# A two-block vision kernel: the experts' tiles gathered through a table of places, 39 of them, and the convolution's channels contracted as 128 and 64 rows

## The chip, the core and the metric

The kernel runs on one core of a Trainium2 chip. The metric is device time in microseconds, the median of several runs; the kernel before takes 1309.79 us (1309.52 to 1310.66, three runs).

## The reference, cut to what matters

The input is (8, 192, 16, 16): eight images, 192 channels, 256 tokens each. Four stages follow each other, each added to the residual: delta-rule attention, a mixture of 8 experts (two per token), a deformable 3x3 convolution with batch norm and GELU, and a second mixture. The change touches the second and the third:

```python
# experts, C = 192, H = 768, NE = 8, K = 2
router_probs = softmax(einsum('btc,ce->bte', x, w_gate))
top_p, top_i = top_k(router_probs, K); top_p = top_p / sum(top_p)
h = gelu(x @ wf[top_i]); o = sum_k top_p[k] * (h[k] @ wp[top_i[k]])

# deformable convolution
offset = clip(conv(x, off_w, off_b), -4, 4); mask = 2 * sigmoid(conv(x, mask_w, mask_b))
# each of 9 taps samples x bilinearly at its place plus offset, times mask
y[b, o, p] = sum_{c, tap} w[o, c, tap] * sampled[b, c, tap, p] + bias[o]
```

## The kernel before

All data is float32. Every stage is a block in which the five engines run their own programs; semaphores order them, and a barrier stands between stages. The order of work on an engine is written out by hand. `steps` and `pairs` unroll the first and the last turns of a loop and run the rest in a hardware loop of two.

**Routing** (`route_experts`, line 700). For each of 8 batches VectorE normalizes two tiles of 128 tokens (L114 in a helper), with a power on GpSimd between (L133). TensorE transposes them (`step`, L783 to 789), ScalarE copies them out (L775), and TensorE multiplies with the gate (L793): transposes and logits of one batch, then those of the next. VectorE then picks two experts per token and works out for every pair (token, expert) a place in a list sorted by expert, each expert's part rounded up to tiles of 128 (L823 to 869, `pos`). GpSimd scatters the rows into that list in DRAM, `f["list"]`, with 32 indirect DMAs (L766); the list was set to zero before (L750). SP loads the experts' weights and those of the convolution (L752 to 755).

**Expert tiles** (`expert_tiles`, line 878). 40 tiles of 128 rows, the most that the rounding can need (`NTI = 2 * NT + NE`). SP loads tile i (L911) when the transposes of tile i-2 have read its buffer; TensorE transposes it (L943), multiplies with its expert's first weight (L952), ScalarE applies GELU, TensorE transposes (L961) and multiplies back (L969), VectorE copies, GpSimd stores the tile to `f["back"]` (L919).

**Convolution** (`deform_conv`, line 1009). For each batch GpSimd gathers the experts' results (L1060), VectorE adds them and normalizes (`norm`, L1192), TensorE transposes into two halves of 96 channels (`channel_major`, L1121), and multiplies them for offsets and masks (`offsets`, L1129, on a padded copy `tP`) and for the taps (`taps`, L1139: 2 tiles of tokens x 4 quarters of 432 columns x 2 halves of channels; each product is two passes for float32). ScalarE copies the taps out (L1100). From the offsets VectorE makes bilinear sampling matrices (`matrices`, L1209), TensorE transposes them (`turn`, L1152, through three PSUM banks `pM`, copied by VectorE and ScalarE in turn) and multiplies them with the taps (`sample`, L1163); VectorE adds the bias (L1238). The order on TensorE is: transposes of b+1, turn of b, offsets of b+1, sample of b, taps of b+1. On VectorE it is: copies of the turn, result of b, matrices of b+1, norm of b+2.

Of the kernel before, what the change touches and what calls it, by code (L numbers as in the profile page):

```python
# [18 lines left out]
ds = bass.ds  # L19
# [14 lines left out]
NTI = 2 * NT + NE  # L34
# [665 lines left out]
def route_experts(nc, io, k, f, cw, s_cw):  # L700


    with ExitStack() as ctx:
# [7 lines left out]
        zero = p.sb("zero", [P, C])  # L711
# [24 lines left out]
        (s_c, s_one1, s_z, s_zd, s_stat, s_mv, s_ve, s_rstd, s_tn, s_tt, s_tc, s_lg, s_mx, s_sh, s_ex, s_top, s_den, s_idx, s_idf, s_rec,  # L736
         s_gate, s_one, s_both, s_cnt, s_cum, s_cmp, s_tl, s_tb, s_cmt, s_tef, s_te, s_pl, s_plb, s_sel, s_posf, s_pos, s_sc) = p.sems(
            "c one1 z zd stat mv ve rstd tn tt tc lg mx sh ex top den idx idf rec gate one both cnt cum cmp tl tb cmt tef te pl plb sel "
            "posf pos sc")
# [17 lines left out]
        @block.gpsimd  # L757
        def _(g):
            g.memset(zero[:], 0.0).then_inc(s_z, 1)
            steps(g, B, lambda b, x: rstd(g, b, w[x], k["mhalf"], s_ve, s_rstd))  # L760
            g.wait_ge(s_zd, 16)
            g.wait_ge(s_tn, 2 * B)
            g.wait_ge(s_pos, 1)
            for t in range(NT):
                for j in range(2):
                    g.indirect_dma_start(f["list"], bass.IndirectOffsetOnAxis(ap=f["pos"][:, t, j:j + 1], axis=0), tn[:, t, :], None,  # L766
                                         bounds_check=NTI * P - 1).then_inc(s_sc, 16)
            g.wait_ge(s_sc, 16 * 2 * NT)

        @block.scalar  # L770
        def _(act):
            def step(b, x):
                act.wait_ge(s_tt, b + 1)
                since(act, s_lg, b - 1)
                nc.scalar.copy(tC[x][:], pC[x][:]).then_inc(s_tc, 1)  # L775

            steps(act, B, step)
            act.wait_ge(s_sh, 1)
            nc.scalar.activation(ex[:], ex[:], ACT.Exp).then_inc(s_ex, 1)

        @block.tensor
        def _(pe):
            def step(b, x):  # L783
# [5 lines left out]
                last.then_inc(s_tt, 1)  # L789
                pe.wait_ge(s_tc, b + 1)  # L790
# [5 lines left out]

            pe.wait_ge(s_c, 16 * 5)
            for b in range(B):
                step(b, b % 2)
# [4 lines left out]
            pe.matmul(pN[:, 0:NT * NE], ones[:], both[:].rearrange("p t e -> p (t e)"), start=True, stop=True).then_inc(s_cnt, 1)  # L804

        @block.vector
        def _(v):
# [61 lines left out]
            v.tensor_copy(f["pos"][:], posf[:]).then_inc(s_pos, 1)  # L869

# [4 lines left out]
            v.tensor_copy(f["expert"][:], tef[0:1, :]).then_inc(s_te, 1)  # L875


def expert_tiles(nc, io, k, f):
# [3 lines left out]
    with ExitStack() as ctx:  # L882
# [15 lines left out]
        def pairs(eng, step):  # L898

            step(0, 0)  # L900
            with eng.Fori(0, NTI // 2 - 2) as c:
                step(2 * c + 1, 1)
                step(2 * c + 2, 0)
            for i in range(NTI - 3, NTI):
                step(i, i % 2)

        @block.sync
        def _(sp):
            def load(i, x):
                since(sp, s_tx, i - 1)  # L910
                sp.dma_start(xs[x][:], f["list"][ds(i * P, P), :]).then_inc(s_ld[x], 16)  # L911

            steps(sp, NTI, load)

        @block.gpsimd
        def _(g):
            def store(i, x):
                g.wait_ge(s_ys, i + 1)
                g.dma_start(f["back"][ds(i * P, P), :], ys[x][:]).then_inc(s_st[x], 16)  # L919

            steps(g, NTI, store)
            for x in range(2):
                g.wait_ge(s_st[x], 16 * NTI // 2)

        @block.scalar
        def _(act):
# [5 lines left out]
            steps(act, NTI, step)  # L932
# [76 lines left out]
def deform_conv(nc, io, k, y, f, cw, s_cw):  # L1009
# [6 lines left out]
    with ExitStack() as ctx:  # L1016
# [5 lines left out]
        tC = p.sb("tC", [HC, 2, L])  # L1022
        tP = p.sb("tP", [HC, 2, PADW, PADW])
# [7 lines left out]
        pC = p.ps("pC", [HC, 2, L])  # L1031
# [44 lines left out]

        HALF = len(lots) // 2

        @block.scalar
        def _(act):  # L1080
            def tokens(b):
                act.wait_ge(s_tt, b + 1)
                since(act, s_k, 8 * b)
                nc.scalar.copy(tC[:], pC[:]).then_inc(s_tc, 1)
                since(act, s_of, b)
                nc.scalar.copy(tP[:, :, 1:1 + SIDE, 1:1 + SIDE], pC[:].rearrange("p h (y x) -> p h y x", y=SIDE)).then_inc(s_tp, 1)

            def offsets(b):
# [31 lines left out]
        def _(pe):  # L1120
            def channel_major(b):  # L1121
                since(pe, s_tp, b)
                pe.wait_ge(s_tn, 2 * b + 2)
                for t in range(TPB):
                    for h in range(2):
                        last = pe.transpose(pC[:, h, t * P:(t + 1) * P], tn[:, t, h * HC:(h + 1) * HC], k["ident"][:])
# [12 lines left out]
            def taps(b):  # L1139
# [4 lines left out]
                for t in range(TPB):  # L1144
                    for q in range(4):
                        since(pe, s_yk, 8 * b + 4 * t + q - 1)
                        for h in range(2):
                            last = pe.matmul(pK[q % 2][:, 0:QK], tC[:, h, t * P:(t + 1) * P], wd[:, h, q * QK:(q + 1) * QK],  # L1148
                                             start=h == 0, stop=h == 1)
                        last.then_inc(s_k, 1)  # L1150
# [12 lines left out]
            def sample(b):  # L1163
                pe.wait_ge(s_yk, 8 * b + 8)
# [938 lines left out]
```

## Time and profile before

| What | Value |
|---|---|
| median of three runs | 1309.79 us |
| the profiled execution | 1307.08 us, span 1305.4 us |
| TensorE passes | 994.8 us busy, 76% of the span |
| VectorE, ScalarE, GpSimd | 612.4, 403.9 and 160.3 us busy |
| mean granted TensorE clock | 0.87 |
| read from and written to HBM | 24.75 and 12.58 MB |

Times in the rows are microseconds from the start of the span. A row of the timeline has the start, the length, the engine, the line of the kernel, the operation, output <- inputs by the program's names, the shape and the count of instructions merged in it; in brackets stands how long the engine was idle before and what ended that. PE is TensorE's passes, PEld its weight loads, DVE VectorE, ACT ScalarE, POOL GpSimd, SP SyncE; a q behind the name is the engine's sequencer. The lengths of passes are modelled, so the distance of their starts says more. A granted clock of 1.0 is 2.4 GHz, one of 0.5 is 1.2 GHz.

### The profile page before, as it was taken

To read this page: it belongs to the slowest core of one execution; us is meant where nothing else is said; L and a number is where in the kernel's file an instruction comes from. 1 tells how busy PE (TensorE), PEld (TensorE's weight loads), DVE (VectorE), ACT (ScalarE), POOL (GpSimd) and SP (SyncE) were. 2 spreads that over 40 slices of the span, in tenths; PEclk is the share of its full clock that TensorE was granted. 3 is DMA by queue.
4 is the path that set the end of the run, shared out by engine and by line. 5 is a ranking of instruction groups with operands and counts; after the bars stand their busy time and mean duration, and the time that the engine had idled before them with its cause. 6 is when DMAs were issued, how large, how long until landed. Compare 5 with 4: busy or idle time off the path is not lost. (4 is left out here: it accounts for less than half of the span.)

```text
span 1305.4 us, 31977 instructions
## 1 busy us (share of the span) xinstructions
PE 994.8 (76%) x12650; PEld 780.7 (60%) x12651; DVE 612.4 (47%) x1344; ACT 403.9 (31%) x717; POOL 160.3 (12%) x178
## 2 busy tenths in 40 slices
PE   7847417776504999999759999999824289999997
PEld 5637416765402777777527777777723267777775
DVE  5644678996400232232244444443278544444433
ACT  3434326772100111111022222222221044555553
POOL 0000002442072100000041111100012000000000
PEclk9977757998555999999969999999955599999999
DMA  2111100003951110111010000000011000000000
GB/s 63 31 18 18 14 0 2 0 0 96 289 151 40 36 36 30 36 36 30 25 37 13 13 13 12 12 0 0 7 53 40 6 1 1 7 7 6 11 8 13
DMA packets 52229, 39.60 MB, mean 30 GB/s; under 512 B 31089, under 2 KB 47217, under 8 KB 51857
## 3 DMA queue, kind: packets, MB, share of 16 engines
q1 hardware_dynamic: 47186, 28.69, 8.3%
q0 software_dynamic: 4992, 10.23, 2.5%
q8 instruction: 32, 0.52, 0.2%
q14 instruction: 19, 0.16, 0.0%
HBM read 24.75 MB, written 12.58 MB: 29 GB/s over the span
## 5 line engine op out<-in xcount | busy, mean ns | idle before, releaser
L952 PE MATMUL et_pH<-ffn_wf,et_xT 96*128 x320 | 117.3, 511 | 3.8 <-DVE et_xT L992 0.6
L1665 PE MATMUL mx_pF<-mx_yC,all_w 97*128 97x256 f32 x384 | 97.6, 403 | 1.4 <-ACT mx_yC L1579 0.8
L1170 PE MATMUL dc_pY<-dc_yk,dc_sm 128*128 128x192 f32 x576 | 95.7, 328 | 0.7 <-ACT dc_sm L1109 0.7
L1170 PEld LDWEIGHTS dc_pY<-dc_yk,dc_sm 128*128 128x128 f32 x576 | 93.4, 190 | 3.8 <-issue 3.8
L1148 PE MATMUL dc_pK<-conv_wd,dc_tC 96*128 96x432 f32 x256 | 94.8, 529 | 0.0
L930 ACT ACTIVATE et_hid<-et_pH 128x768 f32<-128x768 f32 x40 | 32.4, 811 | 200.5 <-PE et_pH L952 200.5
L1880 DVE TENSOR_REDUCE mx_nmz<-mx_pS 128x8 f32<-128x2048 f32 x24 | 55.0, 2293 | 83.4 <-PE mx_pS L1710 83.3
L1000 DVE COPY et_ys<-et_pO 128x192 f32<-128x192 f32 x40 | 14.3, 358 | 157.7 <-PE et_pO L969 157.7
L1665 PEld LDWEIGHTS mx_pF<-mx_yC,all_w 97*128 97x128 f32 x384 | 73.3, 198 | 23.6 <-issue 8.8
L969 PEld LDWEIGHTS et_pO<-ffn_wp,et_hT 128*128 128x128 f32 x480 | 80.2, 190 | 11.7 <-issue 1.4
L952 PEld LDWEIGHTS et_pH<-ffn_wf,et_xT 96*128 96x128 f32 x320 | 59.3, 195 | 46.3 <-issue 15.7
L969 PE MATMUL et_pO<-ffn_wp,et_hT 128*128 x480 | 84.7, 326 | 1.1 <-DVE et_hT L997 1.1
L1148 PEld LDWEIGHTS dc_pK<-conv_wd,dc_tC 96*128 96x128 f32 x256 | 48.1, 190 | 41.3 <-issue 41.3
L382 POOL TENSOR_TENSOR dc_nMp<-delta_nM,all_bp 96x768 f32<-96x768 f32 x16 | 40.0, 2501 | 197.5 <-SPq L525 135.4
L943 PE MATMUL et_pX<-all_ident,et_xs 128*96 128x128 f32 x80 | 15.8, 280 | 56.3 <-DMA et_xs<-tokens_by_expert 56.3
L1606 ACT ACTIVATE mx_pe<-mx_pS 128x1024 f32<-128x1024 f32 x48 | 46.5, 1021 | 33.8 <-PE mx_pS L1726 33.6
L1238 DVE TENSOR_TENSOR conv_y<-dc_pY,conv_pb 128x384 f32<-128x384 f32 (+1 forms) x8 | 4.5, 558 | 109.6 <-PE dc_pY L1170 109.6
L1100 ACT COPY dc_yk<-dc_pK 128x432 f32<-128x432 f32 x64 | 33.2, 518 | 61.9 <-PE dc_pK L1148 61.9
L919 POOL DMA_DIRECT2D outputs_by_expert<-et_ys x40 | 21.7, 542 | 224.0 <-DVE et_ys L1000 224.0
L943 PEld LDWEIGHTS et_pX<-all_ident,et_xs 128*96 128x96 f32 x80 | 10.2, 129 | 58.7 <-issue 57.3
L992 DVE COPY et_xT<-et_pX 96x256 f32<-96x256 f32 x40 | 16.4, 410 | 54.9 <-PE et_pX L943 54.9
L997 DVE COPY et_hT<-et_pT 128x768 f32<-128x768 f32 x40 | 38.3, 957 | 7.3 <-PE et_pT L961 5.5
(273 smaller groups left out, 1901.7 us busy)
## 6 DMA issues: line engine op xcount, KB each, us to landing
ffn_wf<-in_wf SPq DMA_DIRECT2D x8, 576.0 KB, 17.0
ffn_wp<-in_wp SPq DMA_DIRECT2D x8, 576.0 KB, 17.0
tokens_by_expert<-re_zero SPq DMA_DIRECT2D x1, 3840.0 KB, 14.7
et_xs<-tokens_by_expert SPq DMA_DIRECT2D x40, 96.0 KB, 1.9
outputs_by_expert<-et_ys POOLq DMA_DIRECT2D x40, 96.0 KB, 1.9
dp_xs<-in_x SPq DMA_DIRECT2D x8, 192.0 KB, 2.6
delta_V<-delta_Vt SPq DMA_DIRECT2D x96, 16.0 KB
out<-mx_yo SPq DMA_DIRECT2D x8, 192.0 KB, 2.1
```

The lines of the kernel that those rows point to most:

```text
L382: return eng.tensor_tensor(out[:].rearrange("p g (h i) -> p g h i", h=blocks), bcast(src, 2, blocks), bcast(mask[:].rearrange("p (h i) -> ...
L930: nc.scalar.activation(hid[:].rearrange("p (a c) -> p a c", a=2), pH[:, :, 0:HW], ACT.Gelu_apprx_tanh).then_inc(s_gl, 1)
L943: last = pe.transpose(x3[:, h, :], xs[x][:, h * HC:(h + 1) * HC], k["ident"][:])
L952: last = pe.matmul(pH[:, a, 0:HW], xT[x][:, h, :], f["wf"][:, h, ds(e, 1), a * HW:(a + 1) * HW].rearrange("p e c -> p (e c)"), start=h == ...
L969: last = pe.matmul(pO[x][:, 0:C], hT[:, j // 3, j % 3, :], f["wp"][:, ds(e, 1), j, :].rearrange("p e c -> p (e c)"), start=j == 0, stop=j ...
L997: v.tensor_copy(hT[:], pT[:, :, 0:3, :]).then_inc(s_ht, 1)
L1100: nc.scalar.copy(yk[:, t, q * QK:(q + 1) * QK], pK[q % 2][:, 0:QK]).then_inc(s_yk, 1)
L1148: last = pe.matmul(pK[q % 2][:, 0:QK], tC[:, h, t * P:(t + 1) * P], wd[:, h, q * QK:(q + 1) * QK], start=h == 0, stop=h == 1)
L1170: last = pe.matmul(y3[:, t, :], sm[:, q, t * P:(t + 1) * P], yk[:, q % 2, (q // 2) * C:(q // 2 + 1) * C], start=q == 0, stop=q == NK - 1)
L1606: last = nc.scalar.activation(pe_[:, 2 * a:2 * a + 2, :, :], pS[:, 2 * a:2 * a + 2, :, :], ACT.Exp)
L1665: last = pe.matmul(bank[:, a, :], w1[:, h, col + a * P:col + (a + 1) * P], yC[x][:, h, :], start=h == 0, stop=h == 1)
L1880: v.tensor_reduce(nmz[:, :, :, 0].rearrange("p t q -> p q t"), pS[:], AXX, ALU.max, negate=True).then_inc(s_nm, 1)
```

## The change

It has two parts. In the routing, the tokens are stored once in their own order (`tok`), by GpSimd, batch by batch. From the places VectorE makes two tables of ones and zeros for each of the 32 columns of pairs: which tile the place is in (`ish`, times the token's number) and which row (`isl`). TensorE multiplies them, summed over all columns, even and odd ones into rows 0 to 38 and 64 to 102 of a bank; one more product adds the halves and transposes them into a table that tells for each row of each tile which token stands there (`slot`). The tiles are gathered from `tok` through that table by GpSimd, and stored by SP; there are 39 of them. In the router TensorE's transposes go one batch ahead of its logits.

In the convolution the channels are split as 128 and 64. The 64 rest channels of both tiles of tokens are packed into the upper and the lower half of one tile, with their weights twice, and multiplied one after the other on rows 0 to 63 and 64 to 127; the taps go by quarters first, on four banks, two of which are the turn's. The norm of batch b+2 goes ahead of the result of b on VectorE. The diff, cut:

```diff
-NTI = 2 * NT + NE
+NTI = 2 * NT + NE - 1
+HI = 64
@@ route_experts, SP
-            sp.wait_ge(s_z, 1)
-            sp.dma_start(f["list"].rearrange("(t p) c -> p t c", p=P), bcast(zero[:], 1, NTI)).then_inc(s_zd, 16)
+            for dst, name in ((low, "low"), (ident2, "ident2"), (number, "number")):
+                sp.dma_start(dst[:], io[name]).then_inc(s_hn, 16)
@@ route_experts, GpSimd
-            steps(g, B, lambda b, x: rstd(g, b, w[x], k["mhalf"], s_ve, s_rstd))
-            ...
-                    g.indirect_dma_start(f["list"], bass.IndirectOffsetOnAxis(ap=f["pos"][:, t, j:j + 1], axis=0), tn[:, t, :], None,
-                                         bounds_check=NTI * P - 1).then_inc(s_sc, 16)
+            def step(b, x):
+                rstd(g, b, w[x], k["mhalf"], s_ve, s_rstd)
+                g.wait_ge(s_tn, 2 * b + 2)
+                g.dma_start(f["tok"][ds(b * TPB * P, TPB * P), :].rearrange("(t p) c -> p t c", p=P),
+                            tn[:, ds(2 * b, 2), :]).then_inc(s_tok, 16)
+            steps(g, B, step)
+            g.wait_ge(s_tok, 16 * B)
@@ route_experts, ScalarE
+            for q in range(2):
+                nc.scalar.copy(owner[HI * q:HI * q + NTI, :], pI[HI * q:HI * q + NTI, :]).then_inc(s_ow, 1)
@@ route_experts, TensorE
             for b in range(B):
-                step(b, b % 2)
+                if b + 1 < B:
+                    channel_major(b + 1, (b + 1) % 2)
+                logits(b, b % 2)
...
+            for n in range(2 * NT):
+                q, quarter = n % 2, n // (NT // 2)
+                pe.wait_ge(s_isl, quarter + 1)
+                pe.wait_ge(s_ish, 2)
+                last = pe.matmul(pI[HI * q:HI * q + NTI, :], ish[:, n, :], isl[:, n, :], start=n < 2, stop=n >= 2 * NT - 2)
+            last.then_inc(s_in, 1)
+            pe.wait_ge(s_ow, 2)
+            pe.matmul(pS[:], owner[:], ident2[:], start=True, stop=True).then_inc(s_sl, 1)
@@ route_experts, VectorE
+            v.tensor_scalar(cut[:, 0, :], pos, P - 1, None, ALU.bitwise_and).then_inc(s_cut, 1)
+            v.tensor_scalar(cut[:, 1, :], pos, 7, None, ALU.logical_shift_right).then_inc(s_cut, 1)
+            v.tensor_copy(cuf[:], cut[:]).then_inc(s_cuf, 1)
+            v.tensor_tensor(ish[:], bcast(tnum[:], 1, 2 * NT), bcast(cuf[:, 1, :], 2, NTI), ALU.is_equal).then_inc(s_ish, 1)
+            v.tensor_tensor(ish4, ish4, bcast(number[:], 2, 2 * NTI), ALU.mult).then_inc(s_ish, 1)
+            for n in range(4):
+                part = slice(n * NT // 2, (n + 1) * NT // 2)
+                v.tensor_tensor(isl[:, part, :], bcast(low[:], 1, NT // 2), bcast(cuf[:, 0, part], 2, P), ALU.is_equal).then_inc(s_isl, 1)
...
+            v.wait_ge(s_sl, 1)
+            v.tensor_copy(f["slot"][:], pS[:])
@@ expert_tiles: SP now stores as GpSimd did before; GpSimd
+            for i in range(NTI):
+                x = i % 2
+                if i >= 2:
+                    g.wait_ge(s_tx, i - 1)
+                    g.wait_ge(s_ld[x], 16 * (i // 2))
+                g.indirect_dma_start(xs[x][:], None, f["tok"], bass.IndirectOffsetOnAxis(ap=f["slot"][:, i:i + 1], axis=0),
+                                     bounds_check=NT * P - 1).then_inc(s_ld[x], 16)
@@ deform_conv, ScalarE
-                nc.scalar.copy(tC[:], pC[:]).then_inc(s_tc, 1)
+                nc.scalar.copy(tC[:], pC[:, 0:3, :]).then_inc(s_tc, 1)
...
+                for h, rows in enumerate((P, P // 2)):
+                    last = nc.scalar.copy(tP[0:rows, h, 1:1 + SIDE, 1:1 + SIDE], ...)
@@ deform_conv, TensorE
-                    for h in range(2):
-                        last = pe.transpose(pC[:, h, t * P:(t + 1) * P], tn[:, t, h * HC:(h + 1) * HC], k["ident"][:])
+                    pe.transpose(pC[:, t, :], tn[:, t, 0:P], k["ident"][:])
+                pe.transpose(pC[:, 2, :], tn[:, 1, C - P:C], k["ident"][:])
+                for t in range(TPB):
+                    last = pe.transpose(pC[0:C - P, 2 + t, :], tn[:, t, P:C], k["ident"][:])
...
+                for q in range(4):
+                    cols = slice(q * QK, (q + 1) * QK)
+                    if q > 1:
+                        pe.wait_ge(s_yk, 8 * b + 2 * q - 2)
+                    for t in range(TPB):
+                        pe.matmul(bank(q, t), tC[:, t, :], wd[:, 0, cols], start=True, stop=False)
+                    for t in range(TPB):
+                        rows = slice(t * P // 2, (t + 1) * P // 2)
+                        pe.matmul(bank(q, t), tC[rows, 2, :], wd[rows, 1, cols], start=False, stop=True).then_inc(s_k, 1)
             def turn(b):
+                pe.wait_ge(s_yk, 8 * b + 8)
...
             def sample(b):
-                pe.wait_ge(s_yk, 8 * b + 8)
@@ deform_conv, VectorE, step
+                if exists(b + 2, B):
+                    norm(b + 2, x)
                 v.wait_ge(s_y, b + 1)
                 v.tensor_tensor(y[:, ds(2 * b, 2), :], y3, bcast(pb[:], 1, TPB), ALU.add).then_inc(s_out, 1)
                 if exists(b + 1, B):
                     matrices(b + 1)
-                if exists(b + 2, B):
-                    norm(b + 2, x)
@@ layouts: rest_once for the offsets' weights, rest_twice for the taps'
+def rest_once(w):
+    w = np.asarray(w).reshape(C, -1)
+    return np.stack([w[0:P], np.pad(w[P:C], ((0, 2 * P - C), (0, 0)))], axis=1)
+def rest_twice(w):
+    w = np.asarray(w).reshape(C, -1)
+    return np.stack([w[0:P], np.tile(w[P:C], (2, 1))], axis=1)
```

`bank(q, t)` is `pK[t]` for even quarters and `pM[t]` for odd ones.

## Rows read from the trace of the kernel before

**Rows 1.** Busy time by stage: stretch, length, five engines, clock, DMA share, GB/s

```profile
314.00:346.00 32.00, 22.54 (x96) 18.86 (x96) 13.46 (x66) 5.93 (x9) 5.99 (x9) 0.51 0.94 275
...
360.00:407.00 47.00, 0.00 (x0) 0.00 (x0) 0.89 (x3) 0.01 (x1) 31.39 (x32) 0.50 0.40 119
...
666.00:931.50 265.50, 253.26 (x1472) 189.40 (x1472) 115.34 (x213) 69.30 (x137) 29.73 (x31) 0.99 0.03 9
```

**Rows 2.** Timeline of the router, from 314 to 346 us

```profile
316.63 9.78 SPq L752 DMA_DIRECT2D ffn_wf<-in_wf  x1
...
320.96 1.07 PE L788 MATMUL re_pC<-all_ident,re_tn 128*96 128x128 f32 x4
...
322.35 0.67 DVE L114 TENSOR_SCALAR re_tn<-all_X,re_mv,re_rs  x2
322.42 0.69 POOL L133 TENSOR_TENSOR re_rs<-re_ve,all_mhalf 128x2 f32<-128x2 f32 x1 [1.46 <-DVE re_ve L107]
...
322.70 1.88 PE L793 MATMUL re_pG<-re_wg,re_tC 96*128 96x8 f32 x8 [0.67 <-ACT re_tC L775]
...
345.75 0.29 DVE L823 TENSOR_REDUCE re_mx<-re_pG 128x16 f32<-128x128 f32 x1 [15.70 <-PE re_pG L793]
```

**Rows 3.** Timeline around the places and the first tile, 358 to 410 us

```profile
358.83 0.42 DVE L865 TENSOR_TENSOR re_sel<-re_one,re_place 128x256 f32<-128x256 f32 x1
...
359.74 0.18 DVE L869 CAST conv_pos<-re_posf 128x32 uint32<-128x32 f32 x1
...
406.98 3.23 SPq L911 DMA_DIRECT2D et_xs<-tokens_by_expert  x3
...
409.05 0.64 PE L943 MATMUL et_pX<-all_ident,et_xs 128*96 128x128 f32 x2 [56.34 <-DMA et_xs<-tokens_by_expert]
```

**Rows 4.** The list's tile: count, min/median/max ns, first and last start

```profile
L766 POOL DMA_INDIRECT tokens_by_expert<-re_tn,conv_pos x32: 969/973/1232, 361.0 to 400.9; - x32
```

**Rows 5.** Instructions of the stage ends, by line: GpSimd's drains, ns and start

```profile
L703 POOLq DRAIN x1: 2667/2667/2667, 403.4 to 403.4; - x1
...
L882 POOLq DRAIN x1: 3325/3325/3325, 649.1 to 649.1; - x1
```

**Rows 6.** Stores of the tiles (ns), and landing of the convolution's 32 gathers

```profile
L919 POOL DMA_DIRECT2D outputs_by_expert<-et_ys x40: 539/539/610, 424.5 to 647.0; - x40
...
DMA to landing us min/median/max: 2.6/2.7/2.8
```

**Rows 7.** Timeline of the tiles: first weight's passes of tiles 2 and 39

```profile
424.63 2.84 PE L952 MATMUL et_pH<-ffn_wf,et_xT 96*128 x8
...
637.49 2.84 PE L952 MATMUL et_pH<-ffn_wf,et_xT 96*128 x8
```

**Rows 8.** Timeline of the convolution: batch 0's end, then one in the middle

```profile
687.67 0.61 PE L1126 MATMUL dc_pC<-all_ident,dc_tn 128*96 128x128 f32 x4 [1.69 <-DVE dc_tn L114]
...
772.04 0.56 DVE L1238 TENSOR_TENSOR conv_y<-dc_pY,conv_pb 128x384 f32 x1 [13.95 <-PE dc_pY L1170]
772.09 11.85 PE L1148 MATMUL dc_pK<-conv_wd,dc_tC 96*128 96x432 f32 x32
...
775.83 5.03 DVE L1228 TENSOR_TENSOR dc_smp<-dc_hat 128x2304 f32<-128x2304 f32 x2
...
783.97 0.52 ACT L1100 COPY dc_yk<-dc_pK 128x432 f32<-128x432 f32 x1 [0.93 <-PE dc_pK L1148]
...
785.12 0.64 PE L1126 MATMUL dc_pC<-all_ident,dc_tn 128*96 128x128 f32 x4 [1.19 <-DVE dc_tn L114]
785.60 4.60 PE L1160 MATMUL dc_pM<-all_ident,dc_smp 128*128 128x128 f32 x36
```

**Rows 9.** Timeline of the second mixture: 32-row groups, 32-column groups, whole array

```profile
1107.01 1.15 PE L1710 MATMUL mx_pS<-mx_kT,mx_qT 32*128 32x256 f32 x16
1108.08 1.07 PE L1735 MATMUL mx_pN<-mx_pe,mx_vs 128*32 128x256 f32 x16
1109.09 2.00 PE L1665 MATMUL mx_pF<-mx_yC,all_w 97*128 97x256 f32 x8
```

More of the change, by code:

```diff
@@ L758, in _ @@
         def _(g):
[L759 to L768 removed]
+            g.memset(owner[:], 0.0).then_inc(s_z, 1)
+            def step(b, x):
[5 more added lines that the diff above has]
+            g.wait_ge(s_tok, 16 * B)
         @block.scalar
@@ L789, in step, with logits @@
                 last.then_inc(s_tt, 1)
+            def logits(b, x):
                 pe.wait_ge(s_tc, b + 1)
@@ L900, in pairs @@
             step(0, 0)
-            with eng.Fori(0, NTI // 2 - 2) as c:
+            n = (NTI - 3) // 2
+            with eng.Fori(0, n) as c:
                 step(2 * c + 1, 1)
                 step(2 * c + 2, 0)
-            for i in range(NTI - 3, NTI):
+            for i in range(2 * n + 1, NTI):
                 step(i, i % 2)
@@ L908, in _, with store @@
         def _(sp):
[L909 to L913, printed above, removed]
+            def store(i, x):
+                sp.wait_ge(s_ys, i + 1)
+                sp.dma_start(f["back"][ds(i * P, P), :], ys[x][:]).then_inc(s_st[x], 16)
+            pairs(sp, store)
+            for x in range(2):
+                sp.wait_ge(s_st[x], 16 * ((NTI + 1 - x) // 2))
         @block.gpsimd
         def _(g):
[L917 to L923, printed above, removed]
+            for i in range(NTI):
[5 more added lines that the diff above has]
+                                     bounds_check=NT * P - 1).then_inc(s_ld[x], 16)
         @block.scalar
@@ L930, in step @@
                 nc.scalar.activation(hid[:].rearrange("p (a c) -> p a c", a=2), pH[:, :, 0:HW], ACT.Gelu_apprx_tanh).then_inc(s_gl, 1)
-            steps(act, NTI, step)
+            pairs(act, step)
         @block.tensor
@@ L1075, in turned, with bank @@
             return pM[n % 3][:, 0:len(blocks), :], sm[:, blocks[0]:blocks[-1] + 1, t * P:(t + 1) * P]
+        def bank(q, t):
+            return (pM[t][:].rearrange("p a c -> p (a c)") if q % 2 else pK[t][:])[:, 0:QK]
         HALF = len(lots) // 2
@@ L1083, in tokens @@
                 since(act, s_k, 8 * b)
-                nc.scalar.copy(tC[:], pC[:]).then_inc(s_tc, 1)
+                nc.scalar.copy(tC[:], pC[:, 0:3, :]).then_inc(s_tc, 1)
                 since(act, s_of, b)
-                nc.scalar.copy(tP[:, :, 1:1 + SIDE, 1:1 + SIDE], pC[:].rearrange("p h (y x) -> p h y x", y=SIDE)).then_inc(s_tp, 1)
+                for h, rows in enumerate((P, P // 2)):
+                    last = nc.scalar.copy(tP[0:rows, h, 1:1 + SIDE, 1:1 + SIDE],
+                                          pC[0:rows, 2 * h:2 * h + 2, :].rearrange("p a (y x) -> p (a y) x", x=SIDE))
+                last.then_inc(s_tp, 1)
             def offsets(b):
@@ L1143, in taps @@
                 last.then_inc(s_ot, 1)
[L1144 to L1150, printed above, removed]
+                for q in range(4):
+                    cols = slice(q * QK, (q + 1) * QK)
[3 more added lines that the diff above has]
+                        pe.matmul(bank(q, t), tC[:, t, :], wd[:, 0, cols], start=True, stop=False)
+                    for t in range(TPB):
+                        rows = slice(t * P // 2, (t + 1) * P // 2)
+                        pe.matmul(bank(q, t), tC[rows, 2, :], wd[rows, 1, cols], start=False, stop=True).then_inc(s_k, 1)
             def turn(b):
+                pe.wait_ge(s_yk, 8 * b + 8)
                 for n, (t, m) in enumerate(lots):
@@ L2053, in layouts @@
     io.update({
-        "wom": np.pad(halves(om.transpose(1, 2, 3, 0).reshape(C, TAPS * OM)).reshape(HC, 2, TAPS, OM),
+        "wom": np.pad(rest_once(om.transpose(1, 2, 3, 0).reshape(C, TAPS * OM)).reshape(P, 2, TAPS, OM),
                       ((0, 0), (0, 0), (0, 0), (0, OMP - OM))),
@@ L2057, in layouts @@
         "sum4": np.tile(np.eye(OMP, dtype=np.float32)[:, :OM], (P // OMP, 1)),
-        "wd": halves(f["L1_conv_proj_w"].reshape(C, C, TAPS).transpose(1, 2, 0)),
+        "wd": rest_twice(f["L1_conv_proj_w"].reshape(C, C, TAPS).transpose(1, 2, 0)),
         "pb": rows(f["L1_conv_proj_b"]),
```

51 lines of the change are left out of this document (36 added, 15 removed).

## The prediction

> **What bounds the kernel now.** I read the table by stage first, then the timeline of the stages that the diff touches. Three stretches matter [rows 1]. From 314 to 346 us the router's TensorE work runs at the lower clock (0.51 of full speed, so 1.2 GHz). From 360 to 407 us TensorE, VectorE and ScalarE do next to nothing while GpSimd is busy 31 of 47 us. From 666 to 931 us TensorE is busy 253 of 265 us, and between 407 and 649 the expert tiles follow each other every 5.75 us [rows 7]. So the second stretch is a hole that one queue makes, and the tiles and the convolution end with TensorE's own passes and its waits.
>
> In the first two stretches one chain is to be seen. Each batch has four transposes (1.07 us), a copy, then eight logit passes (1.88 us); VectorE gets the logits at 345.75 [rows 2] and has the places cast at 359.92 (359.74 + 0.18) [rows 3]. Then GpSimd issues 32 scatters, 361.0 to 400.9, one per 1.29 us [rows 4]. Its drain follows at 403.4 and takes 2.67 us [rows 5]; the barrier takes from 406.1 to 406.98, the first tile's load is issued, and TensorE starts at 409.05 [rows 3]. There are two such drains: the second, 3.33 us, stands between the last store and the convolution [rows 5].
>
> **The change part by part.** All sums are against the profiled execution: 1307.1 us, with a span of 1305.4. The runs shown have their median at 1309.8, 2.7 above it; a difference worked out here is taken off the median.
>
> *Router, up to the places.* The transposes of batch b+1 now go ahead of the logits of batch b, so the copy between them is hidden. Twelve passes of 0.217 us (from the row of eight: (1.88 - 0.36)/7, with 0.36 for the tail of the last) give 2.6 us a batch in place of 3.5 (six pitches between the logits of batch 1, 322.70, and those of batch 7, which end near 345.6) [rows 2]. VectorE's rows must keep up: GpSimd now also issues a store per batch, between two of its powers, and the power feeds VectorE's next rows. That loop is the normalization 0.67, the power 0.69 [rows 2], a store of 0.54 to 1.08 (0.54 is a store of 128 rows [rows 6]; here there are 256), and three handovers of about 0.25, an estimate: together 2.65 to 3.2. I take 2.8, so this loop sets the pace. The first rows stand at 316.7, the last at 316.7 + 7 x 2.8 = 336.3, and after transposes 1.1, copy 0.7 and logits 1.9 VectorE starts at 340.0 in place of 345.75. Places at 354.1. Ends of the start: 338.6 and 342.8.
>
> *The table of places instead of the scatter.* Removed: 361.0 to 406.1 on the path, and the store of zeros. Added on VectorE: three small operations, 0.6 together; two over 32 x 39 = 1248 elements and four over 8 x 128 = 1024. A row of 256 elements takes 0.42 [rows 3], one of 2304 takes 2.52 (half of 5.03) [rows 8], so 1.02 ns an element: 1.43 twice, then 1.2 each. The first quarter is ready at 354.1 + 0.6 + 2.9 + 1.2 = 358.8, the last at 362.4. TensorE then has 32 products of two passes over 128 columns; at the lower clock a pass is 0.217. Even and odd ones go to different column groups. The trace has such groups side by side: after 1108.08, 16 passes of 256 columns on four column groups take 1.01 us [rows 9], where one pass takes 0.216 (below). So 16 x 2 x 0.217 = 6.9 us, to 365.8; in turn it would be 13.9. I take the lower, the nearer row, and keep 7 us for the range. Two copies by ScalarE 0.6, one product 0.8, VectorE's copy 0.2, handovers 0.4, all estimates from the rows of copies and passes above: 367.8. The operations for the expert numbers lie beside TensorE's. GpSimd drains behind VectorE's work; without that cover it is the 2.67 again.
>
> *The first gather.* Barrier 0.9, GpSimd's lag before an indirect DMA 1.1 (359.92 to 361.0), and 2.7 to landing, the median of the convolution's 32 gathers [rows 6], in place of 2.1 for a plain load (406.98 to 409.05): TensorE starts at 367.8 + 4.7 = 372.5, 36.5 us earlier. The weights are no new wait: the DMA engines' share is 0.94 in the router [rows 1], and 3840 KB of zeros make room for 1536 KB of stores.
>
> *The tiles.* Their pitch is (637.49 - 424.63)/37 = 5.75 us [rows 7]; one tile fewer is 5.75 less. GpSimd's gather of tile i is queued behind the transposes of tile i-2, which come two pitches (11.5 us) before those of tile i; 1.1 + 2.7 fits. Stores move to SP, which has nothing else to do. GpSimd's last gather lies some ten us before the end of the tiles, and so does the drain of 3.33: 3.3 less.
>
> *The convolution.* A batch in the middle [rows 8]: taps 772.09 to 783.94, transposes at 785.12 after a wait of 1.19 for the normalized rows, the turn at 785.60. A pass of 432 columns is (11.85 - 0.53)/31 = 0.365 (0.53 for the tail), so one of 256 is 0.216. Before: 32 passes, 11.7. Now 16 whole ones and 16 over 64 rows, in pairs on different halves of the array: 24 x 0.365 = 8.8 if a pair goes side by side. No row has 64-row groups; the nearest has 32-row groups, 16 passes in 1.07 us, four at a time [rows 9]. But changing to and from such groups isn't free: from 1107.01 to 1108.08 stands 1.07 where four rounds are 0.86, then 1.01 where they are 0.86. That is 0.15 to 0.21 a change; I take 0.18. Seven changes within the taps are 1.26: 10.0 instead of 11.7, 1.7 less. The Trainium skill (TensorEngine Tiling (Array Packing), Tiling Modes, Key Properties) says that changing the tiling mode, not merely the tile, drains the engine; that rule speaks against a change that alternates twice in each quarter, and the trace agrees (0.15 to 0.21). By that page's theoretical speedup alone (up to two times at 64 rows) nothing of the 2.9 would be lost; this is the first rival.
>
> The wait of 1.19 goes, because normalizing batch b+2 moves ahead of VectorE's wait for the result, which is 13.95 us long (772.04) [rows 8]. In its place the turn waits for the last two copies of the taps, as the odd quarters use its banks: 2 x 0.52 + 0.15 = 1.2 after the taps, in place of 785.60 - 783.94 = 1.66. So 0.45 less, 2.1 a batch. The sampling matrices end 8.8 us after the taps start (775.83 + 5.03), before 10.0 + 1.2: VectorE is no new bound. This holds for batches 1 to 6: 12.7. Batch 0 gains nothing: its next transposes wait 1.69 at 687.67 for a normalization that stays behind the matrices; one more copy and transpose cost 0.3. Batch 7 has no transposes beside the copies: +0.4. Sum 12.8. Ends: with changes at nothing 21.6, at twice my value 4.
>
> *Sum.* 36.5 + 5.75 + 3.3 + 12.8 = 58.3. 1307.1 - 58.3 = 1248.8 for a profiled run, 1251.5 against the median.
>
> **The rivals.** *Pairs without a price.* If the next mode's weights load under the running pass, the convolution gives 21.6: 1243. Against it: the two changes above; for it: no row has halves. *Pairs in turn.* If the halves don't pass side by side, the change doesn't do what it says: 32 passes and the changes, 1.3 more a batch less 0.45, and 2.5 in the last, a loss of 7.7: 1272. Against it: four 32-row groups do run together. *Stores hold up GpSimd.* SP's first weight load took 9.78 us to issue into full queues [rows 2]. If GpSimd's stores meet the same, its powers and VectorE's rows wait behind them: 10 to 16 us, 1261 to 1268. For it: the engines are full from 316 us on; against: a store has only 256 rows, on another queue. The Trainium skill (DMA: Bandwidth & Descriptors, Issuing engines are not separate DMA queues) says that transfers of all issuing engines share the same 16 DMA engines and interleave; by that rule a store lands late, for which nobody here waits, and no row shows whether its issue stalls. *Column groups in turn:* +7, 1259. *Gathers pace the tiles*, slower than before: the loop turns to the gathers once one takes more than 11.5 us from its release to landing. At 16 us the pitch is 8.0 and 38 tiles lose 85: 1337; past 1309.8 it goes from 14.6 us on. That needs four times 1.1 + 2.7, and the 32 gathers of before land within 2.6 to 2.8 [rows 6].
>
> **How the numbers follow.** Forecast as summed 0.52; pairs without a price 0.15; stores hold up 0.15; column groups in turn 0.07; pairs in turn 0.08; gathers pace 0.03. The predicted time is the first's, 1251. Its own unknowns (1.4 us down or 2.8 up in the router, 4 to 21.6 in the convolution) reach from 1241 to 1263, and the stores and the column groups to 1268; I say 1240 to 1269, which leaves out the pairs in turn and the gathers, 0.11. About 0.2% is what a measurement of this kernel tells from no change. Faster by more than that 0.96, within it 0.01, slower 0.03.
>
> **What would show it.** In the profile after: no indirect DMAs between the places and the tiles, and the first tile's transposes near 372; logits ready near 340; the 32 products within 7 us; a tile pitch still 5.75 with no wait for gathers; no drain of GpSimd last at the end of the tiles; taps of about 10 us with about 0.2 lost at each change (8.8 us for the first rival, 13 for the second), and the turn waiting some 0.5 for the copies behind the transposes. The prediction is wrong if the router's pitch exceeds 3.2 us, if the clock in a stretch differs, or if VectorE's matrices end after the taps.

## The result, and the profile after

The kernel after takes 1252.7 us (median of four runs, 1249.4 to 1256.5) beside 1309.65 for the kernel before: a ratio of 0.955 with a 95% interval of 0.951 to 0.959. The prediction was 1251. A second series of six runs of the same kernel gave 1251.42, ratio 0.9565 (0.9535 to 0.9596). The profiled execution took 1249.98 us, span 1248.3.

Where the 57.1 us between the two spans lie is read from the starts that bound each stage:

| Stretch | before | after | gained | forecast |
|---|---|---|---|---|
| start to the router's first load | 313.87 | 315.58 | -1.7 | 0 |
| to VectorE's first row of the logits | 31.88 | 28.42 | 3.5 | 5.75 |
| to the cast of the places | 13.99 | 13.99 | 0 | 0 |
| to the first tile's transposes | 49.31 | 16.62 | 32.7 | 30.7 |
| to the end of the last tile's copy | 237.63 | 230.25 | 7.4 | 5.75 |
| to the convolution's first instruction | 6.92 | 2.97 | 3.95 | 3.3 |
| to the next stage's first load | 279.04 | 266.93 | 12.1 | 12.8 |
| to the end | 372.76 | 373.54 | -0.8 | 0 |

The first and the last stretch hold nothing of the change. Over all profiles of this study they lie between 313.86 and 320.63, and between 371.2 and 376.7. A stretch in the middle that an edit leaves alone repeats within 0.6 us (the one with the table within 0.8). So a few microseconds are read from the stretches below, and whole times are only given beside them.

The busy table of the kernel after, by stage; columns as in [rows 1], which it answers:

```profile
316.00:344.00 28.00, 20.77 (x96) 19.64 (x96) 13.65 (x65) 5.93 (x9) 11.94 (x16) 0.50 0.91 281
358.00:374.00 16.00, 6.13 (x66) 5.76 (x66) 9.25 (x14) 1.80 (x3) 1.98 (x2) 0.71 0.26 99
608.00:874.50 266.50, 243.12 (x1480) 173.32 (x1480) 118.41 (x224) 65.74 (x145) 39.38 (x41) 0.97 0.05 12
```

The hole of 47 us is 16 us long, and GpSimd is no longer its only worker. The timeline of the same kernel from the router to the tiles, then the last tile ([rows 2, 3, 7] of before):

```profile
326.82 0.67 DVE L115 TENSOR_SCALAR re_tn<-all_X,re_mv,re_rs  x2 [0.76 <-POOL re_rs L134]
...
327.63 1.06 PE L802 MATMUL re_pC<-all_ident,re_tn 128*96 128x128 f32 x4 [0.51 <-DVE re_tn L115]
328.20 0.74 POOL L774 DMA_DIRECT2D tokens<-re_tn  x1 [1.59 <-DVE re_tn L115]
...
328.97 0.72 POOL L134 TENSOR_TENSOR re_rs<-re_ve,all_mhalf 128x2 f32<-128x2 f32 x1
...
330.62 1.06 PE L802 MATMUL re_pC<-all_ident,re_tn 128*96 128x128 f32 x4 [0.42 <-DVE re_tn L115]
...
340.43 3.42 PE L809 MATMUL re_pG<-re_wg,re_tC 96*128 96x8 f32 x16
...
344.00 0.29 DVE L851 TENSOR_REDUCE re_mx<-re_pG 128x16 f32<-128x128 f32 x1 [4.57 <-PE re_pG L809]
357.99 0.18 DVE L897 CAST conv_pos<-re_posf 128x32 uint32<-128x32 f32 x1
...
362.88 5.72 PE L829 MATMUL re_pI<-re_isl,re_ish 128*39 128x128 f32 x64 [11.92 <-DVE re_isl L912]
...
369.68 0.20 DVE L920 CAST conv_slot<-re_pS 128x39 uint32<-128x39 f32 x1 [2.42 <-PE re_pS L832]
...
374.61 0.63 PE L991 MATMUL et_pX<-all_ident,et_xs 128*96 128x128 f32 x2 [4.96 <-DMA et_xs<-tokens,conv_slot]
...
382.84 2.84 PE L1000 MATMUL et_pH<-ffn_wf,et_xT 96*128 x8
388.50 2.84 PE L1000 MATMUL et_pH<-ffn_wf,et_xT 96*128 x8
...
604.50 0.36 DVE L1048 COPY et_ys<-et_pO 128x192 f32<-128x192 f32 x1 [2.39 <-PE et_pO L1017]
607.83 0.64 POOL L1100 MEMSET dc_tP<- 128x648 f32 x1 [22.59 <-POOLq L92]
```

No scatter stands between the places and the tiles ([rows 4] has 32). The router's transposes wait for VectorE's rows in every batch, 3.0 to 3.1 us apart. GpSimd's drain at the end of the tiles (an instruction that closes its queue's part of the stage, ahead of the barrier), by line, answers [rows 5]; it ends at 589.7, 15 us before the last copy:

```profile
L927 POOLq DRAIN  x1: 5700/5700/5700, 584.0 to 584.0; - x1
```

A middle batch of the convolution, timeline of the kernel after ([rows 8]):

```profile
722.35 1.70 PE L1206 MATMUL dc_pK<-conv_wd,dc_tC 128*128 128x432 f32 x4
723.98 1.00 PE L1209 MATMUL dc_pK<-conv_wd,dc_tC 64*128 64x432 f32 x4
724.90 1.72 PE L1206 MATMUL dc_pM<-conv_wd,dc_tC 128*128 128x432 f32 x4
...
726.09 5.03 DVE L1287 TENSOR_TENSOR dc_smp<-dc_hat 128x2304 f32<-128x2304 f32 x2
...
732.62 0.44 PE L1180 MATMUL dc_pC<-all_ident,dc_tn 128*128 128x128 f32 x2
...
733.89 4.65 PE L1220 MATMUL dc_pM<-all_ident,dc_smp 128*128 128x128 f32 x36 [0.50 <-ACT dc_yk L1155]
```

The taps take 732.62 - 722.35 = 10.27 us. The transposes follow without a wait, and the turn waits 0.50 for ScalarE's copies. Batches are 30.57 apart, before 32.49.

### The profile page after: what moved, and what is told of

It is laid out like the page before. It is cut to its first block and busy times, and to the rows that moved or that the text cites. A ratio compares the mean times of both kernels' runs of the same rounds, so it can differ in the third digit from the quotient of the medians.

```text
span 1248.3 us, 31952 instructions
## 1 busy us (share of the span) xinstructions
PE 984.3 (79%) x12696; PEld 767.8 (62%) x12697; DVE 619.2 (50%) x1351; ACT 400.1 (32%) x726; POOL 152.8 (12%) x153
## 5 line engine op out<-in xcount | busy, mean ns | idle before, releaser
L1000 PE MATMUL et_pH<-ffn_wf,et_xT 96*128 x312 | 113.3, 507 | 3.7 <-DVE et_xT L1040 0.6
L970 POOL DMA_INDIRECT et_xs<-tokens,conv_slot x39 | 39.6, 1015 | 205.2 <-PE et_pX L991 171.8
L1295 DVE COPY dc_sm<-dc_pM 128x512 f32<-128x512 f32 (+1 forms) x40 | 25.5, 638 | 34.9 <-PE dc_pM L1220 34.1
L1287 DVE TENSOR_TENSOR dc_smp<-dc_hat 128x2304 f32<-128x2304 f32 x16 | 40.2, 2556 | 0.8
L1220 PE MATMUL dc_pM<-all_ident,dc_smp 128*128 128x128 f32 x288 | 37.3, 279 | 4.1 <-ACT dc_yk L1155 4.0
L597 ACT ACTIVATE dc_Td<-delta_LT,all_bd 96x256 f32 (+1 forms) x96 | 39.8, 493 | 0.7 <-PEq L92 0.7
L383 DVE TENSOR_TENSOR dc_Kd<-delta_KQ,all_bd 96x1536 f32<-96x1536 f32 x16 | 38.2, 2387 | 0.0
L454 PE MATMUL db_pK<-db_kq,db_bKd 32*32 32x48 f32 x1536 | 32.2, 232 | 7.0 <-ACT db_kq L431 4.0
```

The costliest lines, as they stand in the source:

```text
L383: return eng.tensor_tensor(out[:].rearrange("p g (h i) -> p g h i", h=blocks), bcast(src, 2, blocks), bcast(mask[:].rearrange("p (h i) -> ...
L597: last = nc.scalar.activation(bdT[:, :, h * CH:(h + 1) * CH], chunk("T", n), ACT.Copy, scale=k["bd"][:, h * CH:h * CH + 1])
L970: g.indirect_dma_start(xs[x][:], None, f["tok"], bass.IndirectOffsetOnAxis(ap=f["slot"][:, i:i + 1], axis=0), bounds_check=NT * P - 1).the ...
L1000: last = pe.matmul(pH[:, a, 0:HW], xT[x][:, h, :], f["wf"][:, h, ds(e, 1), a * HW:(a + 1) * HW].rearrange("p e c -> p (e c)"), start=h == ...
L1287: v.tensor_tensor(smp[t][:], bcast(h5[:, t, :, 0, :], 3, SIDE), bcast(h5[:, t, :, 1, :], 2, SIDE), ALU.mult).then_inc(s_smp, 1)
```

## The experiments

Twelve kernels, in three series. "Convolution" below is the stretch of the table above (279.04 before, 266.93 after).

### One part alone

```diff
a_table: deform_conv, its weights and their layout as in the kernel before
a_conv:  the same as in the kernel after; routing and 40 tiles as before
```

> The routing and the experts' tiles as in the kernel after, the convolution as in the kernel before. Theory (each part's gain lies in its own stage, as in the forecast): the convolution's 12.1 us between the two profiles come back, the other 45 stay, so about 1264 us (1261 to 1267), with the tiles starting some 59 us after the router's first load as in the kernel after, and batches of the convolution 32.5 us apart. Rival (the stages lean on each other: the convolution profits from what the tables or the stores did to the queues or to the clock): more than half of the 12.1 us stays, 1259 or less.

> The convolution as in the kernel after (128 and 64 rows, normalization moved), routing and 40 tiles as in the kernel before. Theory (gains add up): 12 to 13 us less than the kernel before, 1297 us (1295 to 1299), batches of the convolution 30.6 us apart. Rival (the stages lean on each other): a gain below 6 us, 1304 or more.

Measured: 1264.41 us, ratio 0.9631 (0.9585 to 0.9677), and 1299.55 us, 0.9919 (0.989 to 0.9947). The parts add up stage by stage: with the table alone the convolution takes 278.48, with the convolution alone 267.35. From places to first tile it is 16.84 and 49.36. The stages don't lean on each other by more than 0.6 us. (The time with the convolution alone came out just above the expected 1295 to 1299; its profiled execution took 1297.96, though its last stretch was 2.5 us longer than before, 375.24 against 372.76.)

### Which edit of the convolution carries the gain

```diff
norm_only (a_table, and) / norm_back (kernel after, reversed): VectorE's step
+                if exists(b + 2, B):
+                    norm(b + 2, x)
                 v.wait_ge(s_y, b + 1)
                 ...
-                if exists(b + 2, B):
-                    norm(b + 2, x)
```

> Like the run of the tables alone (convolution's taps as 96 and 96 rows), and of the convolution's edit only the normalization of batch b+2 is moved ahead of VectorE's wait for the result. Theory: the transposes' wait of 1.19 us at the end of the taps goes and nothing takes its place, 1.2 us a batch for six batches, 7 us less than the run of the tables alone, about 1257 us, batches 31.3 us apart. Rival (VectorE's order doesn't matter, the narrower passes carry the gain): within 2 us of the run of the tables alone, about 1264.

> The kernel after with the normalization of batch b+2 put back behind the sampling matrices; the taps stay as 128 and 64 rows. Theory: the taps still take 10.3 us, but the transposes then wait for the normalized rows, which come 13 us after the taps start, so the turn starts at 13.6 instead of 11.5: 2 us a batch, about 12 us over six, 1265 us, the gain of the convolution gone almost whole. Rival (the narrower passes carry their own 1.4 us a batch whatever VectorE does): a loss of 7 us only, 1260, with the rest kept.

Measured: 1256.79 us, 0.9592 (0.9548 to 0.9635), and 1272.93 us, 0.9713 (0.967 to 0.9756). The first is as expected: batches 31.10 apart (31.3 expected), convolution 271.36. The second misses both expectations. Its batches are 34.1 apart and its convolution takes 288.19, 9 us more than with the old taps and the old order. So the 128 and 64 rows alone lose; with the normalization moved first, as in norm_only, the move brings 1.4 of the 1.9 us a batch and the taps 0.5. Timeline of norm_back, at the end of the taps that start at 730.17:

```profile
742.48 0.67 DVE L115 TENSOR_SCALAR dc_tn<-all_X,dc_mv,dc_rs 128x192 f32 x2 [0.84 <-POOL dc_rs L134]
743.21 0.69 PE L1180 MATMUL dc_pC<-all_ident,dc_tn 128*128 128x128 f32 x2 [2.69 <-DVE dc_tn L115]
...
744.33 5.62 PE L1220 MATMUL dc_pM<-all_ident,dc_smp 128*128 128x128 f32 x36
```

The wait of 2.69 was expected; a turn of 5.62 in place of 4.65, and 0.69 in place of 0.44 for the transposes, were not. The busy table of the same run, clock in the third column from the end:

```profile
740.00:743.00 3.00, 0.52 (x4) 0.00 (x0) 2.04 (x11) 0.94 (x2) 1.07 (x2) 1.00 0.00 0
743.00:746.00 3.00, 2.79 (x13) 2.72 (x14) 0.72 (x2) 1.01 (x3) 2.39 (x3) 0.51 0.20 48
```

TensorE comes back from the wait at half clock (1.2 GHz) and works so for some 3 us. Two causes were left: this clock, or ScalarE's copies queued ahead of its turned ones. A kernel that fills the wait tells them apart.

```diff
keep_busy: norm_back, TensorE's step
                 if exists(b + 1, B):
+                    for i in range(18):
+                        pe.transpose(pM[2][:, i % 4, :], k["ident"][:], k["ident"][:])
                     channel_major(b + 1)
```

> The kernel with the normalization put back behind the matrices (1272.9 us, batches 34.1 apart, TensorE at half clock for 3 us after its wait of 2.70 for the normalized rows), and in that wait 18 transposes of the identity that nobody reads, about 2.3 us, into a bank that is free. Theory (the idle wait costs a second time, because the granted clock falls after it): the clock stays at 1.00, the turn takes 4.65 in place of 5.62 and the transposes 0.44 in place of 0.69, batches 32.5 apart, 10 us less: 1263 us. Rival (the longer turn comes from ScalarE's copies queued ahead of its turned ones): batches stay 34.1 apart, 1273.

Timeline and busy table of keep_busy, the same batch:

```profile
741.37 2.19 PE L1236 MATMUL dc_pM<-all_ident 128*128 128x128 f32 x18
744.13 0.44 PE L1180 MATMUL dc_pC<-all_ident,dc_tn 128*128 128x128 f32 x2 [0.58 <-DVE dc_tn L115]
...
744.73 4.60 PE L1220 MATMUL dc_pM<-all_ident,dc_smp 128*128 128x128 f32 x36
```

```profile
743.00:746.00 3.00, 2.42 (x23) 2.15 (x20) 1.30 (x3) 0.99 (x4) 2.50 (x3) 1.00 0.12 32
```

The clock stays, the turn takes 4.60, batches are 32.6 apart and the convolution takes 279.11, 9.1 us less than norm_back. The clock is the cause. With it kept, the shorter taps in the old order take as long as the old taps in the old order (279.11 beside 279.04): the fall of the clock is the whole 9 us. The whole time doesn't show it and misses its expectation of 1263: 1270.54 us, 0.9684 (0.965 to 0.9719), overlaps norm_back's interval. In its profile the stretches without an edit took 6.9 us more than in norm_back's (319.83 + 376.68 against 316.35 + 373.26), which hides most of the gain.

### Side by side or in turn

```diff
one_row: both tiles' last 64 channels on the same rows (tC has a fourth part)
-                        rows = slice(t * P // 2, (t + 1) * P // 2)
-                        pe.matmul(bank(q, t), tC[rows, 2, :], ...
+                        rows = slice(0, P // 2)
+                        pe.matmul(bank(q, t), tC[rows, 2 + t, :], ...
one_col: all 32 products on the first columns, one copy to owner
-                q, quarter = n % 2, n // (NT // 2)
+                q, quarter = 0, n // (NT // 2)
```

> The kernel after with the last 64 channels of both tiles on the same 64 rows of the array (ScalarE makes one more small copy a batch for it), so that the two passes of a pair can't lie side by side; the changes between whole and half passes stay. Theory (a pair goes side by side): each of the 8 pair passes of a batch costs a full 0.365 us more, the taps grow from 10.3 to 13.2 us, 2.9 a batch over seven batches, 20 us and up to 2 for the copy: 1274 us (1271 to 1277). Rival (the two halves already go in turn, the 10.3 come from something else): within 3 us of the kernel after, 1253.

> The kernel after with all 32 products of the table on the first column group, so none lie side by side; one copy by ScalarE less. Theory (two column groups go side by side, and the granted clock rises 4 us into the products): 64 passes in turn, 18 of them at 0.216 us before the clock rises and 46 at 0.108 after, 8.9 us in place of 5.72, 3 us later at the tiles; 1256 us (up to 1261 if the clock doesn't rise; 13.8 us then). Rival (the products wait for VectorE's comparisons or already go in turn): 5.7 us as before, 1253.

one_row: 1270.34 us, 0.9687 (0.9648 to 0.9726), convolution 284.34, 17.4 more. Timeline, TensorE:

```profile
732.14 1.70 PE L1207 MATMUL dc_pK<-conv_wd,dc_tC 128*128 128x432 f32 x4
733.76 1.71 PE L1210 MATMUL dc_pK<-conv_wd,dc_tC 64*128 64x432 f32 x4
735.41 1.72 PE L1207 MATMUL dc_pM<-conv_wd,dc_tC 128*128 128x432 f32 x4
...
745.28 0.44 PE L1181 MATMUL dc_pC<-all_ident,dc_tn 128*128 128x128 f32 x2
```

Four half passes take 1.65 us from start to start of the next group, as four whole ones do, where the kernel after has 0.92. The taps are 13.14 long, 2.87 more, the full price of 8 passes (2.92). Less than 20 us follow because ScalarE's copies have more time: the turn starts 0.91 us after the transposes (746.19), not 1.27. So pairs do pass side by side.

one_col: 1256.16 us, 0.9582 (0.9551 to 0.9614). Timeline, TensorE:

```profile
364.83 9.36 PE L829 MATMUL re_pI<-re_isl,re_ish 128*39 128x128 f32 x64 [11.92 <-DVE re_isl L912]
```

9.36 us in place of 5.72, and 3.4 us more between places and tiles (19.99). Column groups pass side by side too.

### GpSimd's drain

```diff
pool_stores: store(i) on GpSimd, one between the gathers; SP's block removed
+            def store(i):
+                g.wait_ge(s_ys, i + 1)
...
+                if i >= 4:
+                    store(i - 4)
```

> The kernel after with the tiles' stores issued by GpSimd, each behind the gather of the fourth tile after it, instead of SP. Theory (GpSimd's drain at the end of the tiles was last before the change and is hidden since its last gather lies early): the time from the last result of the tiles to the first instruction of the convolution grows from 2.97 us to 6.5 to 7, tiles still 5.75 apart: 1256 us (1255 to 1258). Rival (what was saved is SP's quicker store, not the drain): below 0.7 us.

1259.9 us, 0.9616 (0.9582 to 0.9651). From the last copy to the convolution it now takes 9.95 us, 7.0 more and not 3.5 to 4; the tiles take 230.51 as before. The drain, by line:

```profile
L927 POOLq DRAIN  x1: 6436/6436/6436, 608.4 to 608.4; - x1
```

The drain is the cause, as expected, and its size was wrong: behind 39 gathers and 39 stores it takes 6.44 us, not the 3.33 of 40 stores. The other 0.6 us is the last store: from the last copy to the drain it takes 2.4 us here (605.99 to 608.4), and 1.8 to SP's drain in the kernel after (604.86 to 606.7).

### What the two wrong sizes are worth

```diff
store_behind: GpSimd's step in the router
                 rstd(g, b, w[x], k["mhalf"], s_ve, s_rstd)
+                if not (isinstance(b, int) and b == 0):
+                    store(b - 1)
two_quarters: taps; the same order in ScalarE's copies; turn waits for 8 * b + 6
+        PAIRS = (0, 1, 3, 2)
+                for half in (0, 2):
+                    for q in (half, half + 1):      # whole passes, both tiles
...
+                    for q in PAIRS[half:half + 2]:  # pairs, both tiles
combo: both, and in VectorE's start of the convolution
-            matrices(0)
             norm(1, 1)
+            matrices(0)
```

> The kernel after, but GpSimd issues the store of a batch's normalized rows behind the power of the next batch instead of ahead of it. Theory (the router's pitch of 3.05 us is the loop of normalization, store, power): the loop opens and TensorE's twelve passes set the pace, 2.6 us, so VectorE gets the logits 25.5 us after the router's first load in place of 28.4, 2.9 us less: 1250 us. Rival (TensorE's own passes or the full DMA queues make the 3.05): 28.4 stays, 1253.

> The kernel after, but the taps of two quarters go together: four whole passes, then the four pair passes of both, twice a batch, so 3 changes between whole and half passes within the taps instead of 7; the last pairs in an order by which the turn waits for the copies of one quarter and not two. Theory (each change costs about 0.2 us and the turn waits 0.5 us for the copies): the taps take 9.5 us instead of 10.3 and the turn's wait goes, 1.3 us a batch over six and 0.8 in two: 9 us less, convolution 258 us instead of 266.9, 1244 us. Rival (the loss isn't in the changes but in every pass over 64 rows, or ScalarE's copies become the next wait): taps still above 10.1, less than 3 us gained.

> Both of the above, and VectorE normalizes batch 1 of the convolution ahead of the first sampling matrices instead of behind them. Theory: the store's 2.9, the quarters' 9, and of the wait of 3.20 us that the transposes of batch 1 have now some 2.5: 14 us less than the kernel after, 1238 us. Rival (the gains overlap, since the same copies end last): 8 us or less.

> The kernel after, unchanged, beside the others on the same chip: 1250 to 1256 us, its stages within 0.5 us of the profile shown, except the ones before the router, which no kernel here changes and which have ended between 313.9 and 320.0 us so far.

| Kernel | us | ratio to before (95%) | logits after | convolution |
|---|---|---|---|---|
| after_again | 1251.42 | 0.9565 (0.9535 to 0.9596) | 28.41 | 266.94 |
| store_behind | 1248.46 | 0.9537 (0.9508 to 0.9567) | 24.14 | 267.10 |
| two_quarters | 1243.53 | 0.9496 (0.947 to 0.9523) | 28.42 | 261.35 |
| combo | 1237.31 | 0.9445 (0.9413 to 0.9477) | 24.14 | 255.63 |

store_behind: timeline of the router, TensorE.

```profile
324.10 1.72 PE L814 MATMUL re_pG<-re_wg,re_tC 96*128 96x8 f32 x8
325.67 1.07 PE L807 MATMUL re_pC<-all_ident,re_tn 128*96 128x128 f32 x4
326.53 1.71 PE L814 MATMUL re_pG<-re_wg,re_tC 96*128 96x8 f32 x8
```

No wait stands between the groups, and the pitch is 2.43 us. The loop of normalization, store and power did set the pace; 4.3 us go, more than the 2.9 expected, since twelve passes take 2.43 and not 2.6. The whole time alone wouldn't show it, as the intervals overlap.

two_quarters: timeline of the taps, weight loads (PEld) and matmuls.

```profile
724.78 0.19 PEld L1208 LDWEIGHTS dc_pM<-conv_wd,dc_tC 128*128 128x128 f32 x1 [0.17 <-issue]
725.60 0.30 PEld L1212 LDWEIGHTS dc_pK<-conv_wd,dc_tC 64*128 64x128 f32 x4 [0.62 <-issue]
725.60 0.99 PE L1212 MATMUL dc_pK<-conv_wd,dc_tC 64*128 64x432 f32 x4
...
727.62 1.72 PE L1208 MATMUL dc_pK<-conv_wd,dc_tC 128*128 128x432 f32 x4 [0.30 <-ACT dc_yk L1157]
...
732.37 0.44 PE L1182 MATMUL dc_pC<-all_ident,dc_tn 128*128 128x128 f32 x2
```

The taps from 722.52 to 732.37 are 9.85 long with a new wait of 0.30 for the copies, 9.55 without it; four changes fewer save 10.27 - 9.55 = 0.72, so 0.18 each. Within a mode the next weights load 0.17 us after the last load's end, at a change only after 0.62, with the matmul starting in the same moment. The Trainium skill (TensorEngine Tiling (Array Packing), Tiling Modes, Key Properties) says that changing the mode drains the engine; these rows agree. The convolution gained 5.6 us, not 9. A middle batch gives 1.15, with the new wait in it; the rest was lost behind batch 0. Timeline and busy table of two_quarters there:

```profile
641.92 0.66 PE L1182 MATMUL dc_pC<-all_ident,dc_tn 128*128 128x128 f32 x2 [3.62 <-DVE dc_tn L115]
...
643.01 6.28 PE L1223 MATMUL dc_pM<-all_ident,dc_smp 128*128 128x128 f32 x36
```

```profile
641.00:644.00 3.00, 2.08 (x10) 2.04 (x11) 0.67 (x2) 0.74 (x3) 2.20 (x3) 0.50 0.12 33
```

The same place in the kernel after, timeline:

```profile
641.62 0.41 PE L1180 MATMUL dc_pC<-all_ident,dc_tn 128*128 128x128 f32 x2 [3.20 <-DVE dc_tn L115]
...
642.20 4.63 PE L1220 MATMUL dc_pM<-all_ident,dc_smp 128*128 128x128 f32 x36
```

The taps of batch 0 end sooner, so the wait for the normalized rows of batch 1 grows from 3.20 to 3.62 us, and now the clock falls: the turn takes 6.28 in place of 4.63. combo, which normalizes batch 1 earlier, takes the wait away and with it the fall (its turn takes 4.64 there, timeline):

```profile
635.21 0.44 PE L1187 MATMUL dc_pC<-all_ident,dc_tn 128*128 128x128 f32 x2
...
635.81 4.64 PE L1228 MATMUL dc_pM<-all_ident,dc_smp 128*128 128x128 f32 x36
```

That turn starts 30.9 us after the convolution's first instruction (604.94), 34.4 in the kernel after (642.20 - 607.83). combo gains 11.3 in the convolution and 4.3 in the router. It beats both kernels: 14 us below after_again, with intervals apart. That is the size expected, but not by the expected parts: the two edits of the convolution brought 11.3 where 11.5 were expected, the store 4.3 where 2.9 were.

## Why the prediction was right, and where not

The total is within 2 us, and the change did what the forecast said, but that the total came so close is partly luck: the stretches that the change touches gained 59.65 us for the 58.3 forecast, with the router 2.25 and the convolution 0.7 short, and the table 2.0, the tiles 1.65 and the drain 0.65 over. Of the signs of being wrong that the prediction named, one came: the clock in a stretch differed, twice, to its favour.

- **Router.** Right that VectorE's rows, not TensorE, set the pace. The step that failed is "together 2.65 to 3.2. I take 2.8": the pitch is 3.05 in the middle and 3.0 over all seven steps, 1.4 us in sum. Store, power and normalization are 0.74, 0.72 and 0.67 us, which leaves 0.92 for the three handovers that I put at 0.25 each; 0.71 of it stands between VectorE's rows and the issue of the store (326.82 + 0.67 to 328.20). A second step was too short, "after transposes 1.1, copy 0.7 and logits 1.9": in the new order the logits of batch 6 run between the last transposes and the last logits (16 passes in a row, 3.42 us from 340.43), so 4.6 us follow the last rows (339.43 to 344.00) and not 3.7. So 3.5 us were gained and not 5.75. store_behind shows the loop, and that the edit could have had 4.3 us more.
- **Table.** The first products start 4.7 us after the places, as worked out. "16 x 2 x 0.217 = 6.9 us" failed: 5.72, since the granted clock was 1.00 from 367 us on, while the forecast held it at 0.5. The copies, the last product and the cast took 1.3 and not 2.0. Two us to the good. That the groups lie side by side is shown by one_col. Busy table of the kernel after, clock in the third column from the end:

```profile
367.00:368.00 1.00, 1.00 (x23) 1.00 (x19) 0.23 (x2) 0.00 (x0) 0.00 (x0) 1.00 0.00 0
```

- **First gather.** 374.61 - 369.88 = 4.73, forecast 4.7.
- **Tiles.** The pitch is (595.67 - 382.84)/37 = 5.75 again, and gathers land in 2.7 (median), so nothing paces the tiles. One tile less is 5.75, but 7.4 were gained: TensorE is at full clock 6 us after its first transposes, before it was 11 (the granted clock still stood at 0.50 at 419). From the first tile's transposes to the second tile's first weight, and on to the third's, that is 8.23 and 5.66 us, 8.96 and 6.62 before [rows 3, 7]. All runs with the table have it (230.2 to 230.6), whose products keep TensorE busy until 368.6; that they are why the clock rises sooner was not tried by itself, and no run shows it. Busy table of the kernel after, then busy table and timeline of the kernel before:

```profile
380.00:382.00 2.00, 1.32 (x6) 0.55 (x4) 0.42 (x1) 0.81 (x1) 0.00 (x0) 0.84 0.00 0
```

```profile
417.00:419.00 2.00, 2.00 (x8) 1.68 (x7) 0.75 (x1) 0.00 (x0) 0.00 (x0) 0.50 0.17 49
```

```profile
418.01 3.81 PE L952 MATMUL et_pH<-ffn_wf,et_xT 96*128 x8
```

- **Drain.** Named rightly; 3.95 instead of 3.3. The 0.6 more is the last store, now SP's: 1.8 us from the last copy to SP's drain (604.86 to 606.7), where it was 2.4 to GpSimd's before (646.68 to 649.1). But hiding it is worth 7.0 us against stores that stay on GpSimd: the forecast took the length of the old drain for a queue that now also gathers.
- **Convolution.** 12.1, forecast 12.8. Taps 10.27 for "10.0", each change 0.18 as taken from [rows 9], the turn 1.27 after the taps for 1.2; VectorE's matrices end at 731.12, ahead of the taps' end (732.62), as said. What the forecast didn't see is how much hangs on the moved normalization: "the wait of 1.19 goes" is not one term among others. Without it the shorter taps only lengthen the wait from 1.19 to 2.69, the clock falls behind it, and the convolution is 9 us slower than before.
- **Rivals.** Pairs without a price fell by two_quarters, pairs in turn by one_row, column groups in turn by one_col, gathers pacing the tiles by the pitch. Stores holding up GpSimd came true in a small way only: none stalled (0.74 to 0.97 us to issue, 6.9 from issue to landing in the median), but they lie in the loop of the router.

## What to carry to other kernels

Shortening the work of the engine that sets the pace pays only if what it waits for next comes earlier too: look up the next releaser, and move that first. Where an engine issues a step that others wait for, put stores that nobody waits for behind it. Group passes of one array mode together, and let the queue with the long drain end early.

## What was not expected of the hardware

A wait of 2.6 to 2.7 us of TensorE in six batches of norm_back was each time followed by a longer turn (5.6 to 5.7 us), in the batch shown with some 3 us at half clock, though TensorE had been busy at 1.00 before it; waits of 1.19 in the kernel before, and one of 3.20 in batch 1 of the kernel after, were not (clock 1.00 behind both), while 3.62 at the same place of two_quarters was. So whether a wait costs twice can't be read from its length alone here; a neighbouring edit can tip it. GpSimd's drain at the end of a block took 0.71 us behind 8 stores, 3.33 behind 40, 5.70 behind 39 gathers (its first 1.2 us hold the issue of the last gather, 584.22 to 585.23) and 6.44 behind both kinds, 39 of each.
